# Maxima of batches 1 and 2 spread from memory instead of by matmuls, and the gate sums in four groups instead of five

## The diff under test

The matmul spread is left for batch 0 alone. SyncE stores group 0's maxima and loads the spread rows of batches 1 and 2, ahead of the loads of context 3, keys 8 and x 9 and all later ones. The chain of the second group (bias, logarithm, sums, scan, turn) is moved ahead in each engine's order. The last two groups (batches 11 to 14, and 15) become one of five batches, whose chain starts one batch later than that of the former fourth group.

```diff
--- before.py
+++ after.py
@@ -10,9 +10,9 @@
 NBLK, NCH = 2, 2
 VW = DH + 1
 NG = 3 * NH
-GROUPS = ((0, 3), (3, 7), (7, 11), (11, 15), (15, 16))
+GROUPS = ((0, 3), (3, 7), (7, 11), (11, 16))
 NGRP = len(GROUPS)
-R = 4 * NH
+R = 5 * NH
 NQ = 10
 NK = 12
 DW = S + P
@@ -136,9 +136,9 @@
             return (bank_x if g else bank_n[0][:, 0, :])[:, 0:2 * NBLK * R].rearrange(
                 "p (w r) -> p w r", w=2 * NBLK)
 
-        def ps_m(n, h):
-
-            return bank_n[1 if n in (1, 2) else 0][:, h // 2 if n else 1 - h // 2, :].rearrange("p (h s) -> p h s", h=2)
+        def ps_m(h):
+
+            return bank_n[0][:, 1 - h // 2, :].rearrange("p (h s) -> p h s", h=2)
 
         def place(n):
 
@@ -187,7 +187,7 @@
 
         def chain(n, part):
 
-            return {3: 2, 7: 3, 9: 4}.get(n - part)
+            return {3: 2, 8: 3}.get(n - part)
 
         block = es.enter_context(nc.Block())
         LAST = B + 2
@@ -212,7 +212,7 @@
 
             def load_m(n):
                 sp.wait_ge(m_saved[place(n)[0]], 16)
-                if n > 4:
+                if n > 2:
                     sp.wait_ge(d_done, 4 * (n - 1))
                 sp.dma_start(m_all[n % 2][:], m_dram[NH * n:NH * (n + 1), :].rearrange("h s -> (h s)").partition_broadcast(P)
                              ).then_inc(m_in[n % 2], 16)
@@ -236,6 +236,9 @@
             sp.dma_start(cb[:, S:CB_W], consts_b[:, S:CB_W]).then_inc(cb2_in, 16)
             load_x(8)
             load_k(7)
+            save_m(0)
+            load_m(1)
+            load_m(2)
             load_ctx(3)
             load_k(8)
             load_x(9)
@@ -498,19 +501,19 @@
             decay(0, 2)
             decay(0, 3)
             norm1(8)
+            gate_bias(1)
             tanh_half(1)
             stats1(9)
 
             decay(1, 0)
             decay(1, 1)
-            gate_bias(1)
+            log_forget(1)
             stats1(10)
-            log_forget(1)
             norm1(9)
             decay(1, 2)
             decay(1, 3)
+            running_max(1)
             norm1(10)
-            running_max(1)
             head_max(0)
             head_squares(0)
             head_z(0)
@@ -628,11 +631,11 @@
                 if h == 0:
                     act.wait_ge(cols_copied, g + 1)
                     need(act, num_done, n - 2)
-                    if n >= 3:
-                        act.wait_ge(m_in[n % 2], 16 * ((n - 1) // 2))
-                if n < 3:
-                    act.wait_ge(m_spread, 2 * n + h // 2 + 1)
-                m = ps_m(n, h)[:, h % 2, :] if n < 3 else m_all[n % 2][:, h, :]
+                    if n:
+                        act.wait_ge(m_in[n % 2], 16 * ((n + 1) // 2))
+                if n == 0:
+                    act.wait_ge(m_spread, h // 2 + 1)
+                m = m_all[n % 2][:, h, :] if n else ps_m(h)[:, h % 2, :]
                 nc.scalar.activation(D[u][:, h, 0:S], m, ACT.Exp, bias=cols[:, g, 0, 0, r:r + 1], scale=-1.0)
                 nc.scalar.activation(D[u][:, h, S:DW], m[:, P:S], ACT.Exp, bias=cols[:, g, 0, 1, r:r + 1],
                                      scale=-1.0).then_inc(d_done, 1)
@@ -699,25 +702,25 @@
             decay_exp(1, 3)
 
             copy_qT(7)
+            soft_forget(1)
+            copy_rows(7)
+            copy_qT(8)
             row_rsqrt(9, 9, -1)
             decay_exp(2, 0)
-            soft_forget(1)
-            copy_rows(7)
+            copy_gates(7)
             decay_exp(2, 1)
-            copy_qT(8)
-            copy_gates(7)
             row_rsqrt(10, 10, -1)
+            copy_a(1)
             decay_exp(2, 2)
-            copy_a(1)
             copy_rows(8)
             decay_exp(2, 3)
             head_abs(0)
             squares(0)
+            copy_cols(1)
             copy_gates(8)
             norm_square(0)
             head_rsqrt(0)
 
-            copy_cols(1)
             copy_qT(9)
             copy_rows(9)
             decay_exp(3, 0)
@@ -846,20 +849,13 @@
                         last = nc.tensor.transpose(ps_cols(g)[:, NBLK * i + k, 0:w], src[0:w, g, k * P:(k + 1) * P], ident[0:w, 0:w])
                 last.then_inc(cols_done, 1)
 
-            def spread_m(n, h):
-
-                g, r = place(n)
-                pe.wait_ge(m_done, g + 1)
-                if n == 0:
-                    pe.wait_ge(cols_copied if h else a_copied, 1)
-                if n == 1:
-                    pe.wait_ge(gates_copied, 4)
-                    pe.wait_ge(qT_copied, 4)
-                elif n == 2:
-                    pe.wait_ge(d_done, 8)
+            def spread_m(h):
+
+                pe.wait_ge(m_done, 1)
+                pe.wait_ge(cols_copied if h else a_copied, 1)
                 for v in range(2):
-                    last = nc.tensor.matmul(ps_m(n, h)[:, v, :], ident[:, r + h + v:r + h + v + 1].to_broadcast([P, P]),
-                                            m_row[:, g], start=True, stop=True)
+                    last = nc.tensor.matmul(ps_m(h)[:, v, :], ident[:, h + v:h + v + 1].to_broadcast([P, P]),
+                                            m_row[:, 0], start=True, stop=True)
                 last.then_inc(m_spread, 1)
 
             def keep_warm(count):
@@ -883,8 +879,8 @@
                 pe.wait_ge(c_done, 4 * n + h + 1)
                 if h == 0:
                     pe.wait_ge(v_done, n + 1)
-                    if n == 1:
-                        pe.wait_ge(d_done, 12)
+                    if n == 0:
+                        pe.wait_ge(d_done, 4)
                     need(pe, hn_done, n - 1)
                 nc.tensor.matmul(ps_num[n % 2][:, 0, h, :], D[u][:, h, 0:P], V1[:, n, 0, h, :], start=True, stop=True)
                 nc.tensor.matmul(ps_num[n % 2][:, 1, h, :], D[u][:, h, P:S], V1[:, n, 0, h, :], start=True, stop=False)
@@ -942,37 +938,33 @@
             gates(4)
             scores(0, 0)
             turn_cols(0)
-            spread_m(0, 0)
+            spread_m(0)
             turn_x(5)
             turn_gates(4)
-            spread_m(0, 2)
+            spread_m(2)
             gates(5)
 
             turn_x(6)
             turn_gates(5)
-            spread_m(1, 0)
             gates(6)
             scores(0, 2)
-            spread_m(1, 2)
             turn_gates(6)
             turn_x(7)
 
             scores(1, 0)
             gates(7)
-            spread_m(2, 0)
             turn_x(8)
-            spread_m(2, 2)
             values(0, 0)
             values(0, 1)
             turn_gates(7)
             scores(1, 2)
+            summed_gates(1)
             values(0, 2)
-            summed_gates(1)
+            gates(8)
             values(0, 3)
-            gates(8)
+            turn_cols(1)
+            turn_gates(8)
             scores(2, 0)
-            turn_gates(8)
-            turn_cols(1)
 
             turn_x(9)
             values(1, 0)
```

## What the kernel has to compute

```python
log_fg = jax.nn.log_sigmoid(fg)
cs = jnp.cumsum(log_fg, axis=2)
ltr = jnp.tril(jnp.ones((qh.shape[2], qh.shape[2]), dtype=bool))
log_fg_mat = jnp.where(ltr, cs - jnp.swapaxes(cs, 2, 3), -jnp.inf)
log_D = log_fg_mat + jnp.swapaxes(ig, 2, 3)
max_log_D = jnp.max(log_D, axis=-1, keepdims=True)
D = jnp.exp(log_D - max_log_D)
qk = jnp.einsum('bhsd,bhtd->bhst', qh, kh) / jnp.sqrt(jnp.float32(DH))
C = qk * D
normalizer = jnp.maximum(jnp.abs(jnp.sum(C, axis=-1, keepdims=True)), jnp.exp(-max_log_D))
return jnp.einsum('bhst,bhtd->bhsd', C / (normalizer + EPS), vh)
```

## Where the time went without the edit

| what | value |
|---|---|
| times of three runs | 176.62, 181.08 (median), 184.8 us |
| the profiled execution | 176.65 us, span 174.9 us |
| TensorE busy | 159.9 us (91%); 30.00 of 30 us from 90 to 120 us |
| VectorE, ScalarE, GpSimd busy | 134.2 (77%), 104.2 (60%), 77.5 us (44%) |
| chain that ended last | 75% on TensorE |
| TensorE, VectorE, ScalarE busy from 15 to 30 us | 13.24, 11.01, 10.31 us |
| DMA rate | 338 to 359 GB/s in each slice from 4.4 to 26 us, at most 15 GB/s from 26 to 39 us |
| issue to landing, medians | 4.6 us (m_all), 7.1 us (X), 5.7 us (ctx_in) |
| first group's scan | starts at 19.31, takes 0.67 us |
| first exponential of batch 1 | starts at 27.29 us |
| first exponential of batch 2 | starts at 33.17 us |
| statistics of batch 9 (VectorE) | start at 30.96 us |

### Profiler output for the unedited kernel

How to read it: one execution, slowest core, us unless ns; L and a number is a source line. 1 busy time by engine, 2 the same in 40 slices (tenths; PEclk the granted TensorE clock), 3 DMA queues, 4 the chain that set the end, 5 groups by cost and what they waited for, 6 DMA issues and landing times.

```text
span 174.9 us, 3686 instructions
## 1 busy us (share of the span) xinstructions
PE 159.9 (91%) x1194; PEld 129.9 (74%) x1194; DVE 134.2 (77%) x363; ACT 104.2 (60%) x360; POOL 77.5 (44%) x91
## 2 busy tenths in 40 slices
PE   7797899996999799999799999998999999999663
PEld 5554667784779578878687878877898898899552
DVE  0975928845936798888969649799899997888594
ACT  2375489655176948577577747577497776714430
POOL 2004214431530773528381918285656754724300
PEclk9999999999579999999999999999999999999999
DMA  5999990002920430789171304820753510210105
GB/s 150 359 349 355 357 338 15 4 0 83 309 91 4 183 116 6 189 321 302 39 235 65 120 4 90 316 83 2 197 226 124 177 63 0 66 60 0 60 0 180
DMA packets 19850, 24.64 MB, mean 141 GB/s; under 512 B 1348, under 2 KB 18040, under 8 KB 19832
## 3 DMA queue, kind: packets, MB, share of 16 engines
q1 hardware_dynamic: 18600, 23.19, 41.2%
q10 hardware_dynamic: 1232, 1.22, 2.2%
HBM read 20.16 MB, written 4.25 MB: 140 GB/s over the span
## 4 chain that ended last, share of the span: by engine, by line
PE 75%; DVE 9%; ACT 9%; issue 4%; DMA 2%; DVEq 0%; ACTq 0%
PE bank_a L876 14%; PE bank_f L910 13%; PE bank_n L889 10%; PE bank_n L891 8%; PE bank_n L890 8%; PE bank_x L782 8%; PE bank_f L811 5%; ACT QT L590 2%; DMA X<-in_x 2%; PE bank_f L818 2%; ACT D L636 2%; PE bank_n L861 2%; DVE xn L356 1%; ACT D L637 1%; DVE bst L347 1%
## 5 line engine op out<-in xcount | busy, mean ns | idle before, releaser
L391 DVE TENSOR_TENSOR D<-bank_a,D 128x384 f32<-128x384 f32 x64 | 32.5, 550 | 16.9 <-PE bank_a L876 13.5
L291 POOL TENSOR_SCALAR_AFFINE_SELECT D<-D 128x512 f32<-128x512 f32 x32 | 20.3, 635 | 45.5 <-ACT D L637 45.5
L876 PE MATMUL bank_a<-QT,KT 64*128 64x256 f32 (+1 forms) x256 | 30.3, 356 | 0.0
L636 ACT ACTIVATE D<-m_all,cols 128x256 f32<-128x256 f32 x52 | 26.1, 501 | 5.7 <-DMA m_all<-m_scratch 5.7
L876 PEld LDWEIGHTS bank_a<-QT,KT 64*128 64x128 f32 x256 | 22.5, 190 | 8.3 <-issue 5.7
L910 PE MATMUL bank_f<-w_ffn,x2T 128*128 128x256 f32 x116 | 28.3, 386 | 0.3 <-issue 0.3
L282 POOL TENSOR_TENSOR V<-ctx_in,G 128x512 f32<-128x512 f32 x16 | 16.7, 1042 | 25.8 <-DMA ctx_in<-in_ctx 21.6
L889 PE MATMUL bank_n<-V,D 128*128 128x65 f32 x128 | 25.6, 282 | 0.0
L297 POOL TENSOR_TENSOR hsc<-hn,scale_g 128x512 f32<-128x512 f32 x15 | 20.0, 1337 | 11.8 <-DVE hn L412 11.8
L890 PE MATMUL bank_n<-V,D 128*128 128x65 f32 x128 | 25.2, 279 | 0.0
L891 PE MATMUL bank_n<-V,D 128*128 128x65 f32 x128 | 25.2, 279 | 0.0
(11 more groups left out here) (105 smaller groups left out, 266.1 us busy)
## 6 DMA issues: line engine op xcount, KB each, us to landing
m_all<-m_scratch SPq DMA_DIRECT2D x13, 512.0 KB, 4.6
X<-in_x SPq DMA_DIRECT2D x16, 256.0 KB, 7.1
ctx_in<-in_ctx SPq DMA_DIRECT2D x16, 256.0 KB, 5.7
out<-X SPq DMA_DIRECT2D x15, 256.0 KB, 2.2
KT<-in_ctxT SPq DMA_DIRECT2D x12, 256.0 KB, 7.7
KT<-in_ctxT ACTq DMA_DIRECT2D x4, 256.0 KB, 6.8
cb<-in_cb SPq DMA_DIRECT2D x1, 448.0 KB, 7.7
out<-X SPq DMA_DIRECT2D x2, 128.0 KB, 2.0
```

The source lines that it names most:

```text
L291: nc.gpsimd.affine_select(out=diag, in_=diag, compare_op=ALU.is_ge, fill=0.0, base=0, pattern=[[0, 4], [1, P]], channel_multiplier=-1).the ...
L391: nc.vector.tensor_tensor(D[n % 3][:, h, 0:DW], bank_a[h % 2][:, 0:DW], D[n % 3][:, h, 0:DW], ALU.mult).then_inc(c_done, 1)
L636: nc.scalar.activation(D[u][:, h, 0:S], m, ACT.Exp, bias=cols[:, g, 0, 0, r:r + 1], scale=-1.0)
L876: last = nc.tensor.matmul(bank_a[v][:, lo:hi], KT[r, n % NK, h // 2, blk * P:(blk + 1) * P], QT[r, n % NQ, h // 2, blk * P:S], start=True, ...
```

## On the chip

Faster: a run takes 3.6% less time than it did.

| | times (us) | median | ratio to the kernel before |
|---|---|---|---|
| before | 174.62, 175.59, 176.62, 176.77, 181.08, 184.8 | 176.69 | |
| changed | 168.76, 169.6, 170.44, 173.12, 174.27, 180.13 | 171.78 | 0.9643, 95% interval 0.9557 to 0.9728 |

The changed kernel is faster by 3.6% (2.7 to 4.4). The profiled execution took 173.12 us, span 171.4 us, and is not one of its best: the mean granted clock of TensorE was 1.0 in the two shortest runs, then 0.98, 0.97, 0.958 and 0.933 as the time rises.

What follows compares the result with a forecast made beforehand. TensorE, busy 91% of the span, was taken as the bound. Savings of 1.9 + 1.2 + 1.0 + 1.2 = 5.3 us, less 0.8 for transfers, leave 4.5 us off 179.5: 175 us, between 170 and 181.

Steps and rivals of the forecast that it cites:

- Starting level: The kernel before: a typical run between 176.65 and 181.08 us, taken as 179.5 us, from which the gain is subtracted.
- The idle time of TensorE from 40 to 50 us: Second group's chain: TensorE idles 1.6 us there; if the turn no longer waits, 1.0 us is saved.
- The clock after it: TensorE from 40 to 50 us, granted clock 0.67: the sooner chain saves 1.2 us, about half its cost.
- The fifth gate group: From 116.35 to 117.54 us, where TensorE never rests: the group's sums go, saving 1.2 us.
- The spreads of the maxima by matmul: Batch 2's spreads lie on the chain, saving 1.9 us; batch 1's are hidden behind ScalarE and count nothing.
- The transfers of the spread rows and of the loads behind them: Batch 1's rows land just in time; context 3, x 9 and GpSimd's masks come later: 0.8 us taken off the gain.
- The strongest way to the other side: Spread rows and context 3 land 3 us late, TensorE starves 26 to 34 us, clock halves: 184 us; slower: 0.12.

## Afterwards

### Why the prediction was right

The main cause of the measured gain is the sooner chain of the second gate group. In the kernel before, TensorE turned that group's columns and then stood idle for 1.60 us until ScalarE had copied them out of the one PSUM bank that it needed next; after that the granted clock fell to half for about 5 us. The sooner order alone (the second group's sums, scan and turn moved ahead on three engines) took 172.42 us, against 176.75 us before (ratio 0.9781, 0.9722 to 0.9841), and with only this order taken back the changed kernel took 176.78 us (1.0054, 0.9969 to 1.0139).

The prediction said 175 us within 170 to 181, faster. Direction and range held, with 171.78 us. That the time came out so well inside the range is in part luck, as the terms missed in opposite ways. One by one:

- **Starting level, 179.5 us.** Set too high. It was taken between the profiled execution's 176.65 us and 181.08 us, the median of the first three runs; the median of six was 176.69 us. From there the forecast 4.5 us less gives 172.2 us, so the size of the gain was close (4.9 us by the medians) and the time was not.
- **The idle time of TensorE from 40 to 50 us, 1.0 us.** Right mechanism; by the medians under-sized, by the ratios of the same runs just right: 1.6 or 1.0 us, the step from the kernel with that wait filled by unread matmuls (174.02 us) to the one with the sooner chain alone (172.42 us).
- **The clock after it, 1.2 us.** Right mechanism, sized at less than half: filling the wait with three unread matmuls, and changing nothing else, brought 2.7 us. The forecast counted on half of the low clock's cost coming back; with the sooner chain alone the clock was 1.0 in all four runs.
- **The fifth gate group, that of batch 15 alone, 1.2 us.** Right mechanism, a little under-sized: 1.5 us by two kernels at full clock that differ in the groups alone (172.42 us with five, 170.92 us with four), and 1.5 us again between the traces of the changed kernel with four and with five groups, from batch 4's last-stage matmuls to batch 13's (61.6 and 63.1 us). The forecast counted the sums only; the turn and its 0.45 us wait come on top, and a later wait for VectorE takes some back.
- **The spreads of the maxima by matmul, taken away for batches 1 and 2, 1.9 us.** This step failed in the median. At full clock their matmuls cost 1.3 to 2.2 us (170.92 us with them, 168.76 and 169.6 us without), as forecast. But the ones of batch 1, called hidden and counted as nothing, were what kept TensorE busy: without them it was busy for 5.19 of 7 us instead of 6.81 and, in the profiled run, half clock followed from 31 to 41.6 us. The mean clock was below 1 in four of six runs, and the fall came again in a kernel with five groups and no such spreads (busy for 5.02 of 7 us). With unread matmuls at the same places it was 0.99 to 1.0 in four of four. The median was 0.9 us higher without the spreads (171.78 us) than with them (170.92 us), which is not clear of the noise.
- **The transfers of the spread rows and of the loads behind them, 0.8 us off.** Nothing of it was seen: the rows of batch 1 landed before the exponential wanted them (26.96 us, 27.29 before), and the mask behind the later context 3 did not move (28.79 us, 28.78 before), and VectorE had x 9 in time (30.62 us, 30.96 before). In the kernel with the unread matmuls context 3 was later still, at 29.11 us, and batch 0's last-stage matmuls were as early as with the spreads read and the early transfers out (57.45 and 57.69 us).

The strongest way to the other side was a TensorE that starves from 26 to 34 us and drops to half clock. That came true in part, from the missing matmuls and not from late transfers. It did not end on the other side because the sooner chain stood against it: with the late chain as well, the kernel was no faster than before (176.78 us), and the low clock ran from before 31 us to 56 us in a run of 180.4 us.

So the terms were wrong in opposite ways: the wait and its clock brought 4.3 us together where 2.2 us were forecast, and the spreads and transfers brought nothing to the median where 1.1 us were.

### What to carry to other kernels

Price an idle gap of TensorE twice: the gap, and the half clock that may follow it; here the second (2.7 us) was larger than the first (1.0 to 1.6 us). The same goes for work that is removed: a matmul hidden behind another engine can be what holds the clock, so look at TensorE's busy share ahead of the place, and try unread matmuls in the gap before giving up a change. List the granted clock of every run beside its time; two kernels compared by medians alone can differ by the clock and not by their work.

### What the runs showed of the hardware

The clock fell after short gaps: after one of 1.60 us in the kernel before, and after three waits for ScalarE of 0.76, 0.76 and 0.42 us within about five microseconds in the changed one. It did not fall in every run of the same program: the changed kernel had the full clock in two of six runs and a mean of 0.933 in another, with 168.76 and 180.13 us at the ends. The unread matmuls that cured it cost less than they gave in the one case (1.6 us of work in 1.6 us of idle time, 2.7 us gained) and about as much as they gave in the other (171.89 us against a median of 171.78 us).

A VectorE operation on 128x8 values took 0.17 us near 79 us with the read spreads, and 1.05 us both with the unread matmuls and with the sooner chain alone, where a GpSimd operation of 1.04 us had started 0.01 and 0.02 us ahead of it. That the one held the other is read from these times and not shown by a run.
